# The pick's product moved to the bank of the transposed probabilities, first scores in mid-tile, and the adjacency's sign made a tile ahead

**Profiler page.** How to read it: one execution, slowest core, us unless ns; L and a number is a source line. 1 busy time by engine, 2 the same in 40 slices (tenths; PEclk the granted TensorE clock), 3 DMA queues, 4 the chain that set the end, 5 groups by cost and what they waited for, 6 DMA issues and landing times. The chain is left out here.

```text
span 4185.9 us, 66845 instructions
## 1 busy us (share of the span) xinstructions
PE 3326.6 (79%) x18330; PEld 2621.2 (63%) x18436; DVE 3301.2 (79%) x10072; ACT 1915.2 (46%) x2544; POOL 2921.6 (70%) x3105
## 2 busy tenths in 40 slices
PE   3555568887888888888888878888888887888879
PEld 2444456666666666666666666666666666766667
DVE  5777788887888878878888878887788877878755
ACT  3222244544545435444454544545454544544345
POOL 5777777776777767777777776777677777777700
PEclk9676789999999989999999999999899999999989
DMA  7455666667666666667766675667756676666623
GB/s 260 154 156 167 167 212 206 205 201 210 197 203 208 200 198 210 201 200 202 222 203 207 202 209 191 210 204 198 211 190 206 202 198 194 202 197 193 167 91 108
DMA packets 330988, 812.47 MB, mean 194 GB/s; under 512 B 67555, under 2 KB 199398, under 8 KB 297830
## 3 DMA queue, kind: packets, MB, share of 16 engines
q0 software_dynamic: 147456, 402.85, 35.2%
q1 hardware_dynamic: 130694, 359.98, 24.3%
q10 hardware_dynamic: 52704, 48.00, 3.4%
HBM read 756.02 MB, written 54.53 MB: 194 GB/s over the span
## 5 line engine op out<-in xcount | busy, mean ns | idle before, releaser
L428 POOL DMA_INDIRECT rows<-table,picks x2688 | 2549.7, 949 | 906.4 <-issue 801.4
L913 PE MATMUL att_ps<-wh,prob_t 128*128 128x257 f32 (+1 forms) x4096 | 994.8, 386 | 0.0
L530 DVE TENSOR_TENSOR update_ps<-update_ps,rows 128x256 f32<-128x256 f32 x2816 | 964.9, 419 | 0.0
L984 PE MATMUL z_ps<-gather_h,one_hot 128*128 128x256 f32 x4096 | 939.7, 389 | 6.0 <-DVE one_hot L544 5.2
L984 PEld LDWEIGHTS z_ps<-gather_h,one_hot 128*128 128x128 f32 x4096 | 783.9, 194 | 158.3 <-issue 48.0
L913 PEld LDWEIGHTS att_ps<-wh,prob_t 128*128 128x128 f32 x4096 | 751.5, 193 | 89.7
L428 POOL DMA_INDIRECT rows<-first_table,picks x384 | 363.7, 947 | 145.0 <-issue 134.6
L880 PE MATMUL nbr_ps<-ident_b,nbr_sign 128*128 128x128 bf16 x2048 | 179.3, 238 | 345.5 <-ACT nbr_sign L755 320.4
L544 DVE TENSOR_TENSOR one_hot<-z_ps,source_key 128x2048 f32<-128x2048 f32 x128 | 293.3, 2291 | 150.0 <-PE z_ps L974 146.6
L837 ACT ACTIVATE h<-x,ln_shift,ln_scale 128x256 f32<-128x256 f32 x128 | 76.8, 600 | 731.3 <-DVE ln_shift L682 731.3
L803 ACT ACTIVATE prob_t<-pt_ps 128x512 f32<-128x512 f32 x512 | 303.7, 593 | 213.3 <-PE pt_ps L905 213.1
(11 more groups left out here) (102 smaller groups left out, 4223.6 us busy)
## 6 DMA issues: line engine op xcount, KB each, us to landing
adj_pick<-adj SPq DMA_DIRECT2D x128, 1024.0 KB
adj_att<-adj SPq DMA_DIRECT2D x128, 1024.0 KB
rows<-table,picks POOLq DMA_INDIRECT x2688
x_upd<-x SPq DMA_DIRECT2D x128, 128.0 KB
x_rows<-x ACTq DMA_DIRECT2D x128, 128.0 KB, 2.5
x_att<-x_rows SPq DMA_DIRECT2D x128, 128.0 KB
out<-result ACTq DMA_DIRECT2D x128, 128.0 KB
gather_h<-table SPq DMA_DIRECT2D x7, 2048.0 KB, 18.9
```

The costliest lines, as they stand in the source:

```text
L428: pool.indirect_dma_start(out=rows[:, slot, i * CH:(i + 1) * CH], out_offset=None, in_=first_table if "f" in stages else table, in_offset= ...
L530: written[i % 2] = done(dve.tensor_tensor(half, half, place, ALU.max))
L913: last = pe.matmul(att_ps[:, 0:CH + 1], prob_t[:, q, j, :], wh[:, bass.ds(place, 1), :], start=node_tile == 0, stop=node_tile == TILES_PER ...
L984: last = pe.matmul(row_ps, one_hot[:, node_tile, :], gather_h[:, node_tile, :], start=node_tile == 0, stop=node_tile == TILES_PER_GRAPH - 1)
```

**Starting point.**

| | before |
|---|---|
| time, median of 3 | 4187.94 us |
| time of the profiled execution | 4187.69 us |
| its span | 4185.9 us |
| busy PE, PEld | 3326.6 us (79%), 2621.2 us (63%) |
| busy DVE | 3301.2 us (79%) |
| busy ACT | 1915.2 us (46%) |
| busy POOL | 2921.6 us (70%) |
| mean granted clock of TensorE | 0.913 |
| DMA | 812.47 MB, 194 GB/s |

**Computes.**

```python
h = jnp.maximum(_layernorm(x), 0.0)
# layer 0: for each node the 25 neighbours of lowest index, maximum over their rows
scores = jnp.where(adj != 0, -jnp.arange(N), -inf)
vals, idx = jax.lax.top_k(scores, 25)
agg = jnp.where(valid, h[idx], -inf).max(axis=2)
agg = jnp.where(degree <= 25, jnp.maximum(agg, 0.0), agg)
x = x + relu(concat([h, agg]) @ W0 + b0)
# layer 1: attention over the neighbours
wh = jnp.maximum(_layernorm(x), 0.0) @ W1
e = leaky_relu((wh @ a1)[:, :, None] + (wh @ a2)[:, None, :], 0.2)
x = x + softmax(jnp.where(adj > 0, e, -9e15), axis=2) @ wh
```

**Modification.** The pick's transpose and the 25th row's product go to the bank of `pt_ps`, where the transposed probabilities are. The transpose is issued ahead of the last quarter of the attention product. The first scores of a graph come in that place too, instead of at the end of the step, with their activation and `leaky` moved up to match. ScalarE makes the sign of tile k+2 near the end of step k, instead of that of tile k+1 at its start.

```diff
-        pick_ps, row_ps = z_ps[:, 0:P], z_ps[:, 512:512 + CH]
+        pt_flat = pt_ps[:].rearrange("p a b -> p (a b)")
+        row_ps, pick_ps = pt_flat[:, 0:CH], pt_flat[:, CH:CH + P]
 # VectorE
                 if "g" in stages:
                     make_one_hot()
+                if "c" in stages:
+                    if "t" in stages:
+                        take_off(att, slot)
+                    leaky()
+                    if "t" in stages:
+                        make_mask()
+                        take_off(att + 1, 1 - slot)
...
-                if "c" in stages:
-                    if "t" in stages:
-                        take_off(att, slot)
-                    leaky()
-                    if "t" in stages:
-                        make_mask()
-                        take_off(att + 1, 1 - slot)
 # ScalarE
                     first_tiles()
+                    make_sign(1)
...
-                if "b" in stages:
-                    make_sign(k + 1)
                 if "m" in stages:
                     copy_chunk(0)
...
+                if "c" in stages and "t" in stages:
+                    relu()
                 if "m" in stages:
                     copy_chunk(2)
                     copy_chunk(3)
+                if "c" in stages and "t" not in stages:
+                    relu()
...
-                if "c" not in stages:
-                    attend()
+                attend()
...
+                if "b" in stages and not at(k, TILES - 2):
+                    make_sign(k + 2)
                 if "u" in stages:
                     place = upd % (2 * TILES_PER_GRAPH)
...
-                if "c" in stages:
-                    relu()
-                    attend()
 # TensorE
                     wait(pe, leaky_made, att)
-                    if "t" in stages:
-                        pe.wait_ge(row_copied, TILES)
-                    else:
-                        pe.wait_ge(row_copied, k if "c" in stages else k - 1)
+                    if "t" not in stages:
                         pe.wait_ge(mask_made, att + 1)
...
                 if "m" in stages:
+                    if "g" in stages or at(k, TILES + 1):
+                        pe.wait_ge(row_copied, k - 1)
                     pe.wait_ge(prob_made, mul + 1)
                     transpose_chunk(0)
...
-                if "a" in stages and "c" not in stages and "t" not in stages:
+                if "a" in stages and ("c" in stages) == ("t" in stages):
                     score()
...
+                if "g" in stages:
+                    pe.wait_ge(picks_made, k)
+                    if "m" in stages:
+                        pe.wait_ge(pt_made, (mul + 1) * CHUNKS)
+                    else:
+                        wait(pe, row_copied, k - 1)
+                    pe.transpose(pick_ps, top_keys[:, GATHERED:PICKS].broadcast_to([P, P]), ident[:]).then_inc(pick_ps_made, 1)
+                if "c" in stages and "t" not in stages:
+                    score()
                 if "m" in stages:
                     multiply_chunk(3)
...
-                if "g" in stages:
-                    pe.wait_ge(picks_made, k)
-                    if "a" in stages:
-                        wait(pe, leaky_made, att if "c" in stages else att + 1)
-                    pe.transpose(pick_ps, top_keys[:, GATHERED:PICKS].broadcast_to([P, P]), ident[:]).then_inc(pick_ps_made, 1)
...
-                if "c" in stages:
-                    score()
```

**Effect.** Change in run time: -1.1%.

The kernel after takes 4142.35 us (median of 4 runs, 4135.89 to 4144.76), against 4184.78 us for the kernel before in the same comparison: a ratio of 0.9885, with a 95% interval of 0.9865 to 0.9905. That is 42 us less. The profiled execution took 4135.89 us, with a span of 4134.1 us, 51.8 us under the span of before. The two profiled executions lie further apart than the medians: that of before (4187.69 us) is above its median, that of after is the fastest of its four.

What follows compares the result with a forecast made beforehand. GpSimd's chain of gathers was taken to bound the kernel; some 80 of its 113.5 us of waits for picks and about 5 us at the last graph's start gave 4,188 - 85 = 4,103 us, range 4,070 to 4,150 us.

Steps and rivals of the forecast that it cites:

- What bounds the kernel: GpSimd's chain of gathers: 3,831 us of the 4,186 us span; between tiles it waits only for picks, 113.5 us.
- The floor: Whole kernel with no wait of GpSimd left: about 4,070 us.
- The pick's transpose: VectorE's wait for it, 146.6 us, 1.1 us a tile: nearly all should go.
- The first scores: VectorE's wait behind the scores' activation at seven graph starts, 38.5 us (5.5 us each): should mostly go.
- The early sign: 1.91 us sign ahead of the update's copies, awaited by VectorE for 109.2 us: takes back perhaps 10 to 30 us.
- The rival by which the sign made the kernel slower than before: Copies delayed by 1.91 us in 92 steps, picks about 0.8 us each: 74 us, 4,262 us; chance of slower 0.05.
- Some 80 of 113.5 us go: GpSimd's waits for picks between tiles: some 80 us of the 113.5 us won.
- the 5 us forecast: At the last graph's start: about 5 us won, beside the some 80 us of waits for picks.

**Why the prediction had the way right and the size too large.**

The main cause of the measured gain is that GpSimd, whose chain of gathers sets the time, waits less for picks: 94.0 us before and 55.6 us after (50.3 us in a second execution), each without the 0.30 us that stand ahead of every gather, a gain of 38.4 us, and its last gather starts 39.1 us sooner (3974.07 to 3934.98 us). Most of it comes from the steps around a graph's first scores. The tile behind them waited 37.6 us in seven graphs and now waits for nothing, and 12.2 us came up one tile ahead; the waits at the turn of a graph (its last tile and its second) gave another 17.5 us, and all other places took back 5.1 us. The last tile's share (15.0 to 4.8 us) cannot be put down to one part of the change, as the sum for it fell to between 4.2 and 9.1 us with each of the three parts alone. Two parts of the change carry this: with the pick's product moved alone the kernel took 15 us less (4164.77 us), with the first scores in mid-tile alone 18 us less (4162.44 us), and with both and the sign at its old place 47 and 53 us less in two comparisons. The early sign carries none of the gain in time: alone it left the kernel at 4177.30 us, against 4180.06 us.

- *What bounds the kernel.* The prediction named GpSimd's chain of gathers, with the waits for picks as all that can be won while they run. Right: gather and issue times did not change (948 in place of 949 ns, 800.0 in place of 801.4 us), and the end of the gathers moved by what the waits lost. That a gather's end in the profile is not the arrival of its rows shows in the kernel after, behind the last gather of a graph at 1985.49 us, 0.94 us long: VectorE waited for the rows until 1996.13 us. The Trainium skill (Perfetto Trace Analysis, "DMA Instruction — SWDGE (GPSIMD)") says that such an instruction's end in a profile is the end of making descriptors, not of moving the data; the trace agrees.

- *The floor.* The prediction took all 113.5 us of waiting for picks as winnable, and so put the floor at 4,070 us. Each of the 65 waits holds the 0.30 us of issue that every gather has, so 19.5 us of it could not go, and the floor by the same sum is about 4,090 us.

- *The pick's transpose.* The prediction said that nearly all of the 146.6 us that VectorE waits for it would go. It did: 13.9 us are left. But that is not GpSimd's time. With this part alone the wait fell by 119.2 us (to 27.4 us) and the kernel by 15 us, since VectorE then waited 66.5 us longer for the product of the update (20.5 to 87.0 us), 39.3 us longer for landed rows (270.2 to 309.5 us) and 18.9 us longer for the copies of the update (109.2 to 128.1 us).

- *The first scores.* The prediction said that most of VectorE's 38.5 us behind their activation would go. It fell to 10.4 us. It is the move of both together that does it: with the first scores moved alone the one-hot matrix had to come behind them, VectorE still waited 22.6 us for them, 4.70 us in one such step, and 22.8 us of GpSimd's waiting turned up one tile ahead. In the kernel after VectorE makes the one-hot matrix while the first scores are made, and idled 1.66 us in the same step.

- *The early sign.* The prediction feared that the 1.91 us sign ahead of the copies of the update takes back 10 to 30 us. VectorE's wait for those copies rose by 160.1 us (109.2 to 269.3), but of this only some 8 us reach the time: 4132.88 us with the early sign and 4124.70 us without, at the edge of what the intervals tell apart; on the kernel before it changed nothing (4177.30 against 4180.06 us). Nearly all of it only replaces other waits. In those two kernels, timed on one chip, the wait for the copies is 274.9 us with the early sign and 137.2 us without, while the waits for gathered rows are 262.1 and 359.0 us and those for the product of the update 40.6 and 73.4 us. The rival by which the sign made the kernel slower than before did not come about (4142.35 against 4184.78 us). How the sign delays the copies is plain in the trace of the kernel after: the first copy starts at 2025.70 us, 0.1 us before the recorded end of the sign that began at 2023.89 us, though its own input had been ready since 2024.23 us (a product that started at 2023.62 us and took 0.61 us).

```profile
2023.89 1.91 ACT L756 ACTIVATE nbr_sign<-adj_pick 128x2048 bf16<-128x2048 int32 x1 [0.82 <-ACT h_out L854]
...
2025.70 0.36 ACT L863 ACTIVATE wh<-update_ps 128x256 f32 x1
```

The Trainium skill (PSUM — Partial Sum Buffer, "Engine vs sequencer instructions") calls ScalarE's queue strictly first in, first out; the trace agrees.

- *The term that was mis-sized is what of GpSimd's waiting goes.* "Some 80 of 113.5 us go" measured 37.2 us in the profiled executions, and 4,103 us measured 4142.35 us. The prediction left 33.5 us, little more than the 10 to 30 us that it set aside for the sign, and so treated nearly all the rest as winnable. What stayed is 76.3 us: 69 x 0.30 = 20.7 us of issue that were no wait, some 40 us of real waiting at the turn of a graph and at its first scores (its last tile and its first three: 4.8 + 4.2 + 19.2 + 12.2 us), and 15.1 us elsewhere. The sign is not to blame, as its 8 us are less than what was set aside for it. The end of the kernel gave more than the 5 us forecast: 12.7 us between the profiled executions, and 9.6 us with the first scores moved alone.

Why those 40 us stay is open in part. In the trace after, VectorE waited 6.29 us for the last rows of a graph, until 1996.13 us, and GpSimd then 3.90 us for the picks of that step, until 2020.93 us:

```profile
1985.49 0.94 POOL L429 DMA_INDIRECT rows<-table,picks  x1 [0.30 <-issue]
```

```profile
1996.13 0.76 DVE L528 SCALAR_TENSOR_TENSOR update_ps<-update_ps,rows 128x256 f32<-128x256 f32 x2 [6.29 <-DMA rows<-table,picks]
```

```profile
2020.93 0.94 POOL L429 DMA_INDIRECT rows<-table,picks  x1 [3.90 <-DVE picks L719]
```

The 2 MB load at that time was the suspect, and is not it: with only 0.125 MB loaded the kernel took 4136.49 us, against 4132.88 us on the same chip, and GpSimd waited 70.1 us in place of 68.9 us. The late landing is no single event of the turn either. Wherever VectorE waited for rows, the time from the end of a tile's last gather to their landing can be read, and it grows over the tiles of a graph. In the kernel before it is 1.9 us in the median at the fourth tile and 7.8 to 10.8 us at the last tile of the first seven graphs; with the load cut short it still is 7.5 to 9.8 us at the last tile. At the last tile of the last graph, when no rows of a next graph are stored any more, it is 4.6 us before and 4.0 us after. What makes it grow is not shown.

By the medians the two parts gain more together (47 to 53 us) than apart (15 + 18 us), but GpSimd's waits just add up: 94.0 to 69.4 us with either alone, and to 38.0 and 45.4 us with both in two executions. Whether they really gain more together is not settled.

**What to carry to other kernels.**

Where one engine's chain sets the time, size a change by that engine's own waits, one place in the schedule at a time, and take off the issue gap that stands ahead of every instruction anyway. A shorter wait on an engine ahead of it is worth only what that engine does not then spend on another wait: 119.2 us less for the pick's transpose on VectorE (146.6 to 27.4), moved alone, were worth 15 us. A rare step that does double work on the feeding engine can cost as much as small waits in many steps: here one tile in each of seven graphs held 37.6 of 94.0 us. Two operations that share a bank also fix each other's order, so that freeing the bank and moving the operation may be needed together.

**What was not expected of the hardware.**

A 2 MB load from HBM beside the gathers, 17.6 us to landing in the median of eight in the kernel after, did not show in the time: with 15/16 of it left out, seven times, the kernel was 4136.49 us against 4132.88 us, and VectorE's wait for gathered rows from the second graph on 256.2 us against 261.3 us.
